# Four seams of a transformer block: order of copies, a halved projection, an earlier weight split, a later mixing

## The edit

At the start, ScalarE copies the turned tiles 0 to 3 without a weight copy between tiles 1 and 2; weight parts 1 and 2 follow tile 3, and GpSimd takes the low half of part 1 ahead of scaling part 2. The first k projection is done in two halves of 256 tokens, each waiting only for its own two tiles. At the end of the experts, the last `down_high` stands in front of the last two `hidden_turned`. In the last shared groups each `mix` comes one hidden block later, and the last one after the loop.

```diff
--- before.py
+++ after.py
@@ -730,7 +730,9 @@
             part_scale(0)
             part_low_w(0)
             part_scale(1)
-            for n in range(1, C + 2):
+            part_low_w(1)
+            part_scale(2)
+            for n in range(2, C + 2):
                 if n + 1 < C + 2:
                     part_scale(n + 1)
                 part_low_w(n)
@@ -971,10 +973,12 @@
                     act.wait_ge(prep_done, j + 1)
                     act.activation(xt_hi[:, :, a * P:(a + 1) * P], bank(banks[j]).rearrange("p (c t) -> p c t", c=C),
                                    ACT.Copy, scale=X_SCALE).then_inc(xt_hi_ready, 1)
-                    if a in (1, 3):
-                        part_high((a + 1) // 2)
+                    if a == 3:
+                        part_high(1)
                     if a % 4 == 3 and a + 1 < NT:
                         deviation(a // 4 + 2)
+                    if a == 3:
+                        part_high(2)
                 if kind == "QK":
                     m, g = a
                     act.wait_ge(prep_done, j + 1)
@@ -1142,9 +1146,9 @@
                 expert_pairs(i, False, JP, JP)
             expert_pairs(LANE_TILES - 2, False, JP, JP - 2)
             expert_pairs(LANE_TILES - 1, False, JP - 2, 0)
+            down_high(PAIRS - 1, JP - 1, LANE_TILES - 1)
             for j in (JP - 2, JP - 1):
                 hidden_turned(PAIRS - JP + j, j)
-            down_high(PAIRS - 1, JP - 1, LANE_TILES - 1)
 
             act.wait_ge(e_down, PAIRS)
             act.wait_ge(e_hidden, PAIRS)
@@ -1224,16 +1228,19 @@
                                           XN[:, a, c * P:(c + 1) * P], ident[:, :])
                 elif kind == "QK":
                     m, g = a
-                    if m == C:
-                        pe.wait_ge(xt_lo_ready, 4 * g + 4)
                     pe.wait_ge(att_w_lo, (m + 1) % (C + 1) + 1)
                     w_hi, w_lo = (wq_hi[:, :, wide[m]], wq_lo[:, :, wide[m]]) if m < C else (wk_hi, wk_lo)
-                    for c in range(C):
-                        for w, v in ((w_hi, xt_hi), (w_hi, xt_lo), (w_lo, xt_hi)):
-                            mm = pe.matmul(bank(banks[j]), w[:, c, :], v[:, c, g * BANK:(g + 1) * BANK],
-                                           start=(c == 0 and w is w_hi and v is xt_hi),
-                                           stop=(c == C - 1 and w is w_lo))
-                        inner_item(j, c)
+                    cuts = (0, 2, 4) if (m, g) == (C, 0) else (0, 4)
+                    for t0, t1 in zip(cuts, cuts[1:]):
+                        if m == C:
+                            pe.wait_ge(xt_lo_ready, 4 * g + t1)
+                        for c in range(C):
+                            for w, v in ((w_hi, xt_hi), (w_hi, xt_lo), (w_lo, xt_hi)):
+                                mm = pe.matmul(PS[:, banks[j] * BANK + t0 * P:banks[j] * BANK + t1 * P], w[:, c, :],
+                                               v[:, c, g * BANK + t0 * P:g * BANK + t1 * P],
+                                               start=(c == 0 and w is w_hi and v is xt_hi),
+                                               stop=(c == C - 1 and w is w_lo))
+                            inner_item(j, c)
                 else:
                     pe.wait_ge(att_w_lo, C + 2)
                     for t in range(4):
@@ -1952,7 +1959,9 @@
                     shared_adds(n // HC - 1)
                 if n % HC == HC - 1:
                     hidden_low(n)
-                mix(n - HC * EARLY)
+                if n > HC * EARLY:
+                    mix(n - HC * EARLY - 1)
+            mix(NT - 1)
             shared_adds(3)
```

## The computation

```python
h = layernorm(x)
q, k, v = h @ wq, h @ wk, h @ wv          # 32 query heads, 8 key/value heads, 16 wide
x = x + softmax(causal(q @ k.T / sqrt(16))) @ v @ wo
f = layernorm(x)                           # 2048 tokens
top = top_k(f @ router_w + router_bias, 4) # of 64 experts
gates = softmax(f @ router_w)[top], divided by their sum
routed = sum over top: gate * ((silu(f @ wg[e]) * (f @ wu[e])) @ wd[e])
shared = sum over 2:   (silu(f @ swg[s]) * (f @ swu[s])) @ swd[s]
out = x + routed + shared
```

## The kernel as it stood

| | value |
|---|---|
| runs | 1081.72, 1083.21, 1083.21 us |
| median | 1083.21 us |
| profiled execution's own time | 1084.45 us |
| its span in the profile | 1082.7 us |
| mean granted TensorE clock | 0.994 |
| TensorE (PE) busy | 1031.2 us, 95% |
| VectorE (DVE) busy | 854.8 us, 79% |
| ScalarE (ACT) busy | 649.4 us, 60% |
| GpSimd (POOL) busy | 513.7 us, 47% |

### Profiler output for the unedited kernel

How to read it: one execution, slowest core, us unless ns; L and a number is a source line. 1 busy time by engine, 2 the same in 40 slices (tenths; PEclk the granted TensorE clock), 3 DMA queues, 4 the chain that set the end, 5 groups by cost and what they waited for, 6 DMA issues and landing times.

```text
span 1082.7 us, 29657 instructions
## 1 busy us (share of the span) xinstructions
PE 1031.2 (95%) x9832; PEld 508.0 (47%) x9833; DVE 854.8 (79%) x1331; ACT 649.4 (60%) x1333; POOL 513.7 (47%) x540
## 2 busy tenths in 40 slices
PE   5998899999999999899999999999999999989998
PEld 3534233333333333245544456666666666634443
DVE  5976999999999998288877936787777767858283
ACT  3323688898898889834630316777777767712020
POOL 6631243334434343344881964777667777710000
PEclk9998999999999999999999999999999999999999
DMA  9164121122111210044200066988887798458261
GB/s 261 25 164 116 35 58 46 46 64 68 44 45 57 72 48 24 2 154 149 88 1 1 1 237 201 311 269 282 320 306 254 231 316 302 172 190 284 60 226 39
DMA packets 72409, 150.66 MB, mean 139 GB/s; under 512 B 19460, under 2 KB 20868, under 8 KB 72356
## 3 DMA queue, kind: packets, MB, share of 16 engines
q1 hardware_dynamic: 52404, 109.51, 31.8%
q0 software_dynamic: 18304, 38.86, 10.6%
q10 hardware_dynamic: 1648, 1.58, 0.4%
HBM read 223.90 MB, written 38.80 MB: 243 GB/s over the span
## 4 chain that ended last, share of the span: by engine, by line
PE 62%; DVE 17%; issue 9%; DMA 5%; POOL 4%; ACT 4%; POOLq 0%; DVEq 0%; SPq 0%; ACTq 0%
PE PS L1494 13%; PE PS L1370 11%; PE PS L1476 6%; PE PS L1284 6%; DVE maxes L1576 6%; PE PS L1513 5%; PE PS L1233 5%; PE PS L1165 4%; DVE max_low L1576 4%; PE PS L1262 3%; ACT att L1005 2%; PE PS L1337 2%; PE PS L1453 2%; DMA w_att<-xn_rows,idx 2%; PE PS L1454 2%
## 5 line engine op out<-in xcount | busy, mean ns | idle before, releaser
L1005 ACT ACTIVATE att<-PS 128x512 f32<-128x512 f32 x576 | 312.6, 594 | 51.5 <-PE PS L1262 44.7
L1284 PE MATMUL PS<-att,v_head 128*32 128x256 f32 (+1 forms) x2560 | 178.2, 369 | 0.9 <-POOL att L793 0.9
L1576 DVE TENSOR_REDUCE maxes<-PS 128x2 f32<-128x1024 f32 (+2 forms) x192 | 173.2, 944 | 1.2 <-PE PS L1170 1.1
L1370 PE MATMUL PS<-XN,att 128*128 128x512 f16 x768 | 169.1, 382 | 2.6 <-DVE w_att L1826 2.2
L1576 DVE TENSOR_REDUCE max_low<-PS 128x2 f32<-128x1024 f32 x128 | 153.7, 1212 | 5.5 <-PE PS L1165 3.7
L919 POOL DMA_INDIRECT w_att<-xn_rows,idx x96 | 111.0, 1156 | 60.9 <-ACT idx L1098 36.4
L793 POOL TENSOR_SCALAR_AFFINE_SELECT att<-att 128x512 f32<-128x512 f32 (+1 forms) x96 | 74.9, 787 | 128.1 <-ACT att L1005 127.3
L1262 PE MATMUL PS<-att 50*128 50x512 f16 (+1 forms) x640 | 111.8, 362 | 14.2 <-ACT att L1005 11.8
L1165 PE MATMUL PS<-att 48*128 48x512 f16 (+7 forms) x768 | 115.8, 326 | 9.2 <-DVE max_low L1576 3.9
L1370 PEld LDWEIGHTS PS<-XN,att 128*128 128x128 f16 x768 | 75.0, 98 | 94.1 <-issue 3.5
L1063 ACT ACTIVATE w_att<-PS 128x512 f32<-128x512 f32 x32 | 19.1, 598 | 154.2 <-PE PS L1370 152.0
(11 more groups left out here) (205 smaller groups left out, 1738.3 us busy)
## 6 DMA issues: line engine op xcount, KB each, us to landing
ring<-in_L_ffn_wg_dram SPq DMA_DIRECT2D x96, 512.0 KB
XT<-in_L_ffn_wg_dram SPq DMA_DIRECT2D x96, 512.0 KB
ring<-in_L_ffn_wd_dram SPq DMA_DIRECT2D x96, 256.0 KB
XT<-in_L_ffn_wd_dram SPq DMA_DIRECT2D x96, 256.0 KB
ring<-choice_y SPq DMA_DIRECT2D x16, 1024.0 KB, 5.9
att<-q_stacks SPq DMA_DIRECT2D x60, 128.0 KB, 2.5
xn_rows<-ring SPq DMA_DIRECT2D x16, 256.0 KB, 3.0
out_dram<-X SPq DMA_DIRECT2D x16, 256.0 KB, 6.0
```

Of the source, the lines that this page charges most:

```text
L1005: act.activation(probs[:, n0 % RING, u * BANK:(u + 1) * BANK], bank((2 * n0 + u) % EXP_BANKS), ACT.Exp, scale=HD ** -0.5 / QK_SCALE ** 2). ...
L1284: mm = pe.matmul(PS[32 * r:32 * r + 32, at:at + qn], v_head[b][:, kt, :], probs[:, (NS * b + s) % RING, a:a + qn], start=s in (0, NS0), st ...
L1370: mm = pe.matmul(bank(2 * (n % 2) + k), shared_w[:, 2 * k + w, C * s + c, at:at + P], v[:, c, tokens], start=(c == 0 and w == 0 and v is x ...
L1576: last = dve.reduce_max(out, src, AXX)
```

## Expected

TensorE, busy for 95% of the span, was taken as the bound, with time to come only from its holes: 3.7 + 1.6 + 3.9 = 9.2 us off 1083.2, so 1074.0 us, range 1071.0 to 1078.5.

## Timing with the edit

New time over old: 0.9947, so faster.

| | before | after |
|---|---|---|
| median | 1083.24 us (6 runs, 1081.72 to 1084.79) | 1078.01 us (6 runs, 1074.60 to 1080.84) |
| ratio | | 0.9947, 95% interval 0.9924 to 0.9969 |
| profiled execution, its span | 1084.45, 1082.7 us | 1080.84, 1079.1 us |
| mean granted TensorE clock | 0.994 | 0.994 |

The kernel became 5.2 us faster by the medians, 0.5%. The ratio is not the quotient of the two medians; by it the gain is 5.7 us, and the two differ likewise in the experiments. The forecast was 9.2 us. Here are the page's lines for the changed kernel: span, busy times, and TensorE's busy tenths and granted clock in 27 us slices.

The account below looks back on a forecast made before the run.

Parts of the forecast that it names:

- The start: First projection starts 3.7 us earlier, at about 12.4 instead of 16.12; TensorE, then the limit, keeps this up to attention.
- The prediction's case for a slower kernel: VectorE falls behind late, TensorE pauses, its clock falls, and attention's transfers swallow the early gain: 1086 us; slower 0.03.
- The end of the experts: Before 955.23, ScalarE's last weight copy holds TensorE 1.59 us; moved into ScalarE's idle 4.8 us, it saves 1.6 us.
- The mixing: Before 968.78, moving block 0's mixing one block later removes TensorE's 2.24 us wait and slow matmuls behind: 3.9 us.
- the clock's term, 1.7 us: Matmuls behind the 2.24 us hole run at granted clock 0.92 over 21.3 us, some 1.7 us lost, counted as saved.
- The last mixing: Late in the kernel, 3.11 us of VectorE work moves before the first late shared add, with about 0.9 us slack.
- the fear that VectorE, with two mixings in a row, would fall behind and stop TensorE: Between last hidden product and adds, VectorE lags, tile buffers free late, TensorE pauses; part of the 1086 us case, slower 0.03.

## Afterwards

### Why the prediction was right in its direction and too large in its sum

The measured outcome, 5.2 us off 1083.24 us (ratio 0.9947, interval 0.9924 to 0.9969), has one main cause: two waits of TensorE behind the experts are gone, one of 1.59 us for the last split weights and one of 2.24 us for a hidden product that stood behind a mixing. Without the earlier weight copy and the later mixing, with the start changed alone, the kernel took 1083.24 us beside 1083.96; with these two alone it took 1080.81. The intervals of these two comparisons overlap (ratios 0.9965 to 1.0000 and 0.9958 to 0.9989), so the shares are read from the traces. There the two late parts make the last 150 us of the kernel 4.2 us shorter (151.6 to 147.4 us, traces at full clock compared), and the start adds about 1.4 us. Together that is 5.6 us. The direction was forecast. The time lies in the range given, 1071.0 to 1078.5 us, but only 0.5 us inside its upper end, while single runs lay between 1074.6 and 1080.8 us: that it fell inside is in part luck. The size, 9.2 us, was too large in two terms.

**The start: "TensorE is then the limit up to attention, so I expect the 3.7 us to stay". This step failed.** The first projection did start 3.9 us earlier (12.23 for 16.12), and TensorE was even 4.8 us ahead when it turned the second group of token tiles (18.99 for 23.80), because the first two projections took 6.93 us for 7.84. This the prediction did not have: it put the second projection's need for its weights at 17.5 us, but in the changed kernel that projection started at 16.40. The low part was ready at 15.35, so it had 1.05 us to spare and not 2.1. Then the first V job, the projection to v, waited 1.24 us for the low part of v's weights, in both traces of the changed kernel, and 1.25 with the start changed alone. That chain (VectorE's statistics of the next tokens, ScalarE's deviation, only then ScalarE's high part and GpSimd's low part of the weights) had cost 0.17 us before, being just in time; it moved up by 3.3 us only, and TensorE's larger lead laid it bare.

Averages over the traces show the decay, at three matmuls: the first of the V job, one at the entry to attention, and one about 16 us later, where attention's steady steps begin. With the old start, four traces put them at 33.43, 97.88 and 114.35 us. With the new start, three traces have 30.52, 95.82 and 112.96. So the lead is 2.9, 2.1 and 1.4 us. With ScalarE taking v's weights ahead of the deviation, the V job started at 29.26 and the steady steps at 110.31 us: 4.2 and 4.0 us ahead of the old start's average. So the wait for weights is shown as a cause, for 1.1 to 1.2 us. The 4.0 us overstate it: that one trace also had the shorter of two slow spells of the clock at the entry, worth about 1.0 us. The rest of the decay, 1.5 us between V job and steady steps, lies at the entry's last transfer and in the clock, and both differ between traces of one start: the transfer took 4.84 us in the kernel before and 6.08 us in the changed one, but 4.75 with the start changed alone; the granted clock over the 16 us of the entry was 0.68 or 0.57. It was 0.68 in two of four traces with the old start, in none of the three with the new one, and in the one with the new start and v's weights early. Whether the new start makes the longer slow spell more likely is not settled. The prediction's case for a slower kernel had named attention's transfers as what could swallow the early gain; in part they did.

**The end of the experts, 1.6 us. Right.** The last weight copy, put ahead of the last two turned hidden blocks, fitted into ScalarE's idle time, and the 1.59 us wait was gone in all five traces that had the move. The last stretch with the copy moved alone was 1.58 us shorter than in a like trace without it.

**The mixing, 3.9 us. The mechanism was right; the clock's term, 1.7 us, was mis-sized.** The prediction took the hole in front of the hidden product that the first mixing delayed (2.24 us), and the slow matmuls behind it (1.7 us), as one thing. The hole vanished and moved nowhere else. The slow matmuls were in the kernel before (granted clock 0.92 over 21.3 us). But with the start changed alone the hole was 2.29 us and with the copy moved alone 2.48 us, and the granted clock behind both was 1.00. One trace in three had them, so the mixing is worth about 2.5 to 2.7 us (last stretch 151.59 to 149.11 us, and 150.01 to 147.35), and 1.6 us more in an execution in which the clock falls. The mixing alone measured 2.1 us off by the ratio (0.9981) and 1.6 by the medians. "TensorE: Matmul & The Clock Gate" of the Trainium skill, in its section "What's actually happening", says that the extent of the slow start varies from run to run of one kernel, since the clock gate does not start anew with the kernel. The holes here fit that, being alike with a low clock behind one of three. But each was in another kernel, and no run shows one kernel's hole twice, so that it is chance here is not shown.

**The last mixing, now in front of the first late shared add, and its slack of 0.9 us. Right.** In the changed kernel VectorE ran the last two mixings at one go and then the first late add; TensorE went on without a wait. These are two rows of VectorE and then, from the same stretch, one of TensorE in the timeline of the changed kernel:

```profile
1057.75 6.13 DVE L1942 SCALAR_TENSOR_TENSOR X<-ring,small,X 128x512 f32<-128x512 f32 x8
1063.80 0.68 DVE L1781 SCALAR_TENSOR_TENSOR X<-PS,X 128x512 f32<-128x512 f32 x1
```

```profile
1054.92 20.88 PE L1483 MATMUL PS<-att,XT 128*128 128x512 f16 x96
```

The add ends at 1064.48. The third of the four token tiles, which needs it, starts half way through the 20.88 us, at about 1065.4: some 0.9 us are left. So the fear that VectorE, with two mixings in a row, would fall behind and stop TensorE did not come true.

**What the prediction left out: the experts scatter.** The stretch from attention's end to the last expert pairs took 456.1 us before and 459.4 in the changed kernel's first trace, which ate 3.3 us of the gain seen there. It is no fixed effect of the change: the second trace of the same kernel had 455.7 us, and no instruction of the stretch was changed. In the first trace TensorE waited 3.4 us there for gathered rows, in the second 0.7. An effect on the average is not ruled out: the four traces in which one late part or both are missing lie between 456.1 and 456.8 us; of the four that have both, three lie between 458.5 and 459.4, and the fourth is the 455.7. A rival, that the earlier weight copy lengthens the experts, was put to the test with the copy moved alone: 456.7 us. Scatter of this size is enough to hide the 1.6 us of the weight copy alone in timed runs (ratio 0.9992, 0.9972 to 1.0012), and to explain that one comparison gave the full change 5.2 us and another 7.1 us by the medians (1077.64 beside 1084.77).

### What to carry to other kernels

When an engine that was the limit is given a lead, look at every later operand that used to come just in time: here one that cost 0.17 us cost 1.24 us after the lead. Price a slow-clock spell behind a gap as a chance, not as a part of the gap, until a second trace shows it again. To attribute gains of one or two microseconds in a kernel whose runs scatter by more, compare stretches of traces between the same two instructions, and let the timed medians judge the sum.

### What the runs showed of the hardware

- The same kind of gap on TensorE (2.24, 2.29 and 2.48 us, ahead of the same matmul) was followed by a granted clock of 0.92 over 21 us in the first case and of 1.00 in the other two.
- The slow spell at attention's entry has two lengths in otherwise like traces: a granted clock over 16 us of 0.68 in three of them and 0.57 in five. With 0.57 the way from entry to steady steps took about 1.0 us longer.
- A stage that gathers and scatters rows by indirect transfers beside streamed weights (the expert stretch) took between 455.65 and 459.39 us in two executions of one and the same kernel. TensorE's waits for gathered rows were 3.4 us in the longer one and 0.7 in the shorter. The execution with v's weights early also had a gap of 2.17 us within the stretch, with a granted clock of 0.83 over the ten microseconds around it. The rows are that gap and that window:

```profile
874.19 3.63 PE L1503 MATMUL PS<-ring,w_att 128*64 128x256 f32 x16 [2.17 <-issue]
```

```profile
870.00:880.00 10.00, 7.83 (x64) 5.11 (x62) 5.34 (x13) 4.77 (x12) 5.38 (x5) 0.83 0.92 345
```
